# Row maxima of two score banks in one VectorE operation

**Profile.** The page is one execution under the profiler, slowest core; times in us unless marked ns, Lnnn a source line. Parts: engine busy times, 40 slices in busy tenths (PEclk is TensorE's granted clock), DMA queues, the critical chain, the costliest instruction groups (busy, mean ns, idle before and its releaser), DMA issues. The chain is left out here.

```text
span 414.0 us, 6791 instructions
## 1 busy us (share of the span) xinstructions
PE 351.6 (85%) x2375; PEld 235.9 (57%) x2375; DVE 285.6 (69%) x582; ACT 216.8 (52%) x387; POOL 202.2 (49%) x240
## 2 busy tenths in 40 slices
PE   1787999998387878899888998899998699999991
PEld 1776878877253425554545545444543587777781
DVE  4864589878579757798587985978731366868632
ACT  2656343546124754577545775567665246363450
POOL 6138255588606781567705787033222054444441
PEclk9999899999687888999999999999999999999996
DMA  8900000113642423235222453111000000101011
GB/s 257 282 2 1 0 2 0 28 27 125 221 124 64 123 93 119 66 110 171 79 80 65 121 163 100 58 41 40 4 3 0 2 1 2 51 2 51 2 52 54
DMA packets 24307, 28.79 MB, mean 70 GB/s; under 512 B 5072, under 2 KB 20432, under 8 KB 24272
## 3 DMA queue, kind: packets, MB, share of 16 engines
q1 hardware_dynamic: 24272, 28.33, 22.8%
HBM read 13.44 MB, written 11.53 MB: 60 GB/s over the span
## 5 line engine op out<-in xcount | busy, mean ns | idle before, releaser
L923 DVE TENSOR_REDUCE mneg<-bank 128x1 f32<-128x384 f32 (+3 forms) x176 | 106.7, 636 | 35.9 <-PE bank L612 35.2
L1159 ACT ACTIVATE pT<-bank 128x512 f32<-128x512 f32 x160 | 90.4, 595 | 45.7 <-PE bank L636 45.3
L1279 POOL TENSOR_TENSOR hl<-hf,hh 128x512 fp32r<-128x512 f32 (+1 forms) x48 | 64.9, 1353 | 83.1 <-ACT hh L1096 83.1
L1327 POOL TENSOR_SCALAR_AFFINE_SELECT pT<-pT 128x512 f32<-128x512 f32 x64 | 39.8, 637 | 75.9 <-ACT pT L1159 75.7
L607 PE MATMUL bank<-kst,qst 96*128 96x128 bf16 (+3 forms) x256 | 65.4, 315 | 13.1 <-DMA qst<-expand 6.9
L415 PE MATMUL bank<-xh,guh 128*128 128x512 f32 x176 | 71.1, 404 | 2.8 <-DVE hf L814 1.8
L417 PE MATMUL bank<-xl,guh 128*128 128x512 f32 x176 | 69.5, 395 | 0.0
L636 PE MATMUL bank<-qst,kst 99*128 99x512 bf16 (+3 forms) x256 | 62.0, 307 | 6.1 <-ACT pT L1159 3.7
L814 DVE SCALAR_TENSOR_TENSOR hf<-bank,s_gu,sg 128x512 f32<-128x512 f32 (+1 forms) x48 | 35.8, 745 | 40.2 <-ACT sg L1088 25.6
L1096 ACT ACTIVATE hh<-hf 128x512 fp32r<-128x512 f32 (+1 forms) x48 | 30.3, 631 | 55.1 <-DVE hf L814 48.4
L415 PE MATMUL bank<-dh,hh 128*128 128x256 f32 (+1 forms) x192 | 50.9, 298 | 8.9 <-POOL hl L1279 8.7
(11 more groups left out here) (128 smaller groups left out, 524.0 us busy)
## 6 DMA issues: line engine op xcount, KB each, us to landing
qst<-expand SPq DMA_DIRECT2D x16, 384.0 KB, 4.0
expand<-parts SPq DMA_DIRECT2D x12, 384.0 KB, 3.0
q_swap<-q_raw SPq DMA_DIRECT2D x24, 128.0 KB, 2.3
expand<-parts SPq DMA_DIRECT2D x12, 256.0 KB, 3.2
out_dram<-X SPq DMA_DIRECT2D x4, 512.0 KB, 3.2
X<-L_attn_x_dram SPq DMA_DIRECT2D x1, 1536.0 KB, 9.4
expand<-parts SPq DMA_DIRECT2D x12, 128.0 KB, 3.5
kst<-expand SPq DMA_DIRECT2D x4, 384.0 KB, 3.7
```

Source lines behind the costliest of these rows:

```text
L923: dve.tensor_reduce(mneg[:, g % 2, heads[0]:heads[-1] + 1, j], acc[:, 0:keys * len(heads)].rearrange("p (a k) -> p a k", k=keys), AX.X, AL ...
L1159: act.activation(pT[:, g % 2, i, :], p_bank[w % P_BANKS][:, :], ACT.Exp, scale=float(HD) ** -0.5).then_inc(exp_done, 1)
L1279: pool.tensor_tensor(hl[0:rows, i, :], hf[0:rows, i % 2, :], hh[0:rows, i, :].bitcast(F32), ALU.subtract).then_inc(hl_done, 1)
L1327: pool.affine_select(out=view, in_=view, compare_op=ALU.is_ge, fill=0.0, base=0, pattern=[[0, count], [1, P]], channel_multiplier=-1).then ...
```

**Timings so far.**

- median of 3 runs: 418.21 us
- profiled execution, its time: 415.7 us
- its span: 414.0 us
- granted TensorE clock, mean: 0.958
- TensorE matmul busy: 351.6 us (85%)
- VectorE busy: 285.6 us (69%), 582 instructions
- ScalarE busy: 216.8 us (52%)
- GpSimd busy: 202.2 us (49%)
- row maxima (L923): 106.7 us, 176 operations, mean 636 ns
- idle of VectorE before them: 35.9 us

**Computes.**

```python
x = x + 0.5 * ffn(layernorm(x))      # int32 weights, dequantized; hidden 704
x = x + attn(layernorm(x))
x = x + 0.5 * ffn(layernorm(x))

def attn(x):
    q, k, v = x @ Wq, x @ Wk, x @ Wv         # 16, 4 and 4 heads of 16
    q, k = rope(q), rope(k)
    scores = where(causal, (q @ k.T) / 4, finfo.min)
    return softmax(scores) @ v @ Wproj

def ffn(x):
    return (silu(x @ Wg) * (x @ Wu)) @ Wd
```

**Change tried.** The four ring banks become one PSUM tensor. Score units 1 and 2, 3 and 4, 5 and 6, 7 and 8, 9 and 10 of a slot are reduced by one VectorE operation each, issued at the even step; unit 0 stays alone. A place of the ring is left empty (None) wherever a pair would begin at an odd bank. Some jobs move: both x transposes go to one step, v goes from the end of the first slot to the start of the second, qkv by one step, and both projections go to one step.

```diff
--- before.py
+++ after.py
@@ -86,10 +86,10 @@
 
 SUMS_AT, STATS_AT, AGGR_AT, DEVIATION_AT = (1, 5), [(2, 0), (2, 2), (2, 4), (2, 6)], (2, 8), (3, 9)
 NORMALIZE_AT = [(0, 0), (0, 0), (0, 1), (0, 1)]
-X_AT = [(0, 3), (0, 5)]
+X_AT = [(0, 3), (0, 3)]
 KV_TILE, Q_TILE = 0, 1
-PROJECT_AT = [(0, 7), (1, 2), (2, 2)]
-V_AT = [(0, 10)]
+PROJECT_AT = [(0, 7), (1, 1), (2, 1)]
+V_AT = [(1, 0)]
 ROPE_AT = [[(pos + 1, i) for i in range(3)] for pos in range(TILES)]
 HIGH_AT = [(pos + 1, 4) for pos in range(TILES)]
 REST_AT = [(pos + 1, 5) for pos in range(TILES)]
@@ -97,7 +97,7 @@
 LOW_AT = [(pos + 1, 7) for pos in range(TILES)]
 
 Y_AT = [(3, 5), (3, 7)]
-PROJ_AT = [(3, 9), (3, 10)]
+PROJ_AT = [(3, 9), (3, 9)]
 
 
 
@@ -112,7 +112,8 @@
 
 JOBS = {}
 for name, places in (("x", X_AT), ("qkv", PROJECT_AT), ("v", V_AT), ("y", Y_AT), ("proj", PROJ_AT)):
-    JOBS.update({step: (name, j) for j, step in enumerate(places)})
+    for j, step in enumerate(places):
+        JOBS.setdefault(step, []).append((name, j))
 
 
 def live(b, g):
@@ -130,8 +131,24 @@
 
 
 
-RING = [(b,) + key for b in range(B + 1) for step in STEPS
-        for key in ([JOBS[step]] if step in JOBS else []) + [("s",) + step] if present(key[0], b)]
+MAXES = (UNITS_S + 1) // 2
+
+
+def ring_uses():
+
+
+    uses = []
+    for b in range(B + 1):
+        for step in STEPS:
+            for key in JOBS.get(step, []) + [("s",) + step]:
+                if present(key[0], b):
+                    if key[0] == "s" and key[2] % 2 == 1 and len(uses) % 2 == 1:
+                        uses.append(None)
+                    uses.append((b,) + key)
+    return uses
+
+
+RING = ring_uses()
 
 
 def build(nc, x, wq, wk, wv, wproj, w_gate, s_gate, w_up, s_up, w_down, s_down, rope, out):
@@ -142,7 +159,9 @@
         def sem(name):
             return ctx.enter_context(nc.semaphore(name))
 
-        bank = [ctx.enter_context(nc.psum_tensor(f"bank{i}", [P, 512], F32)) for i in range(8)]
+        ring = ctx.enter_context(nc.psum_tensor("ring", [P, S_BANKS, 512], F32))
+        bank = [ring[:, i, :] for i in range(S_BANKS)]
+        bank += [ctx.enter_context(nc.psum_tensor(f"bank{i}", [P, 512], F32)) for i in range(S_BANKS, 8)]
         gu_bank = bank[0:4]
         tr_bank = bank[4:6]
         down_bank = bank[6:8]
@@ -279,7 +298,7 @@
 
             kind, a = key[0], key[1:]
             if kind == "s":
-                return smax_done, UNITS_S * (KV * b + a[0]) + a[1] + 1
+                return smax_done, MAXES * (KV * b + a[0]) + (a[1] + 1) // 2 + 1
             if kind == "x":
                 return xl_done, KC * (b + B + 1) + a[0] + 1
             if kind == "qkv":
@@ -555,9 +574,10 @@
                 def take_bank(b, key):
                     at = RING.index((b,) + key)
                     if at >= S_BANKS:
-                        before = RING[at - S_BANKS]
-                        done, count = read_done(before[0], before[1:])
-                        pe.wait_ge(done, count)
+                        before = [use for use in RING[at % S_BANKS:at:S_BANKS] if use]
+                        if before:
+                            done, count = read_done(before[-1][0], before[-1][1:])
+                            pe.wait_ge(done, count)
 
                 def transposes(src, acc, k, ready):
                     for t in range(NT):
@@ -667,9 +687,9 @@
 
                 def iteration(b):
                     for slot, i in STEPS:
-                        key = JOBS.get((slot, i))
-                        if key and present(key[0], b):
-                            job(b, key)
+                        for key in JOBS.get((slot, i), []):
+                            if present(key[0], b):
+                                job(b, key)
                         if present("s", b):
                             scores(b, slot, i)
                         if i == MAXIMA_AT and live(b, slot - 1):
@@ -913,20 +933,25 @@
 
             def attention():
                 def row_max(b, g, i):
-                    j, heads = score_units()[i]
+                    if i % 2 == 1:
+                        return
+                    units = score_units()[max(i - 1, 0):i + 1]
+                    j, heads = units[0][0], [h for _, of in units for h in of]
                     at = KV * b + g
                     keys = P * (j + 1)
                     if i == 0:
                         dve.wait_ge(ml_done, PRIMED + max(at - 1, 0))
                     dve.wait_ge(s_ready, UNITS_S * at + i + 1)
-                    acc = ring_bank(b, ("s", g, i))
-                    dve.tensor_reduce(mneg[:, g % 2, heads[0]:heads[-1] + 1, j],
-                                      acc[:, 0:keys * len(heads)].rearrange("p (a k) -> p a k", k=keys),
+                    k = RING.index((b, "s", g, max(i - 1, 0))) % S_BANKS
+                    scores = ring[:, k:k + len(units), 0:keys * len(heads) // len(units)]
+                    if len(units) < len(heads):
+                        scores = scores.rearrange("p u (a k) -> p (u a) k", k=keys)
+                    dve.tensor_reduce(mneg[:, g % 2, heads[0]:heads[-1] + 1, j], scores,
                                       AX.X, ALU.max, negate=True).then_inc(smax_done, 1)
 
                 def split_max(b, g):
                     at = KV * b + g
-                    dve.wait_ge(smax_done, UNITS_S * (at + 1))
+                    dve.wait_ge(smax_done, MAXES * (at + 1))
                     if at >= 2:
                         dve.wait_ge(mT_ready, PRIMED + at - 1)
                     m, to = mneg[:, g % 2, :, :], mpart[g % 2]
@@ -973,9 +998,9 @@
                                     normalize_tile(b + B + 1, (b + 1) % B, t)
                         if present("s", b):
                             row_max(b, slot, i)
-                        key = JOBS.get((slot, i))
-                        if key and present(key[0], b):
-                            read_job(b, key)
+                        for key in JOBS.get((slot, i), []):
+                            if present(key[0], b):
+                                read_job(b, key)
                         if i == UNITS_S - 1 and present("s", b):
                             split_max(b, slot)
                         if i == HEADS_AT and live(b, slot - 4):
```

**After the run.** The edit cost 2.0% of the run time.

The changed kernel takes 425.98 us, median of 4 runs (424.77 to 426.61), against 417.88 us in the 4 runs of the kernel before beside it. The ratio is 1.0204 with a 95% interval of 1.0161 to 1.0248: slower by 2.0%, 8.1 us. The profiled execution took 426.13 us, its span is 424.4 us (414.0 before), the mean granted TensorE clock is 0.958 as before. In this document a ratio leaves out executions more than 1.5% above the fastest of the same kernel; medians and ranges hold all executions.

What follows compares the result with a forecast made beforehand. In attention TensorE and VectorE are both nearly full and wait alternately, so no engine alone sets the pace. 418.2 us, less 3 for fewer reductions, plus 5.5 for the ring, gives about 420.7 us, range 411 to 429.

Steps and rivals of the forecast that it cites:

- the cost that was set against the gain: In attention: ring hand-over in pairs delays TensorE by 0.35 us a slot over 16 slots, 5 to 6 us, all on the path.
- the gain: VectorE's maxima in attention: 80 of 176 reductions removed, about 0.07 us each, 5 to 6 us in all; about half counts, -3 us.
- the ring: Score banks between TensorE and VectorE: pairs freed together, less slack, skipped banks; 0.35 us a slot, 5 to 6 us.
- two steps of slack in place of three: A score bank had about three steps before its next use; a pair has about two, which must fit a 1.1 us read.
- skipped banks: Ring places skipped to keep pairs even; no size of their own, inside the 0.35 us a slot.
- jobs back to back: The two x jobs and the two projections come in a row; no size of their own, inside the 0.35 us a slot.
- VectorE's later start: VectorE starts a pair only when its second bank is full; no size of its own, inside the 0.35 us a slot.
- freeing in pairs: Four banks freed one by one become two pairs freed together; no size of its own, inside the 0.35 us a slot.
- The step of TensorE that it reckoned with: Steps of 0.95 us in attention, used to count the time before a score bank's next use.
- the split would reach TensorE: VectorE's split of four dependent operations, 0.8 us, comes beside a pair's read and now reaches TensorE.

**Why the prediction was right in its direction and too small in its size.**

The forecast was 420.7 us, in a range of 411 to 429, with slower the likeliest. Measured were 425.98 us. The side was right, but the loss was put at 2.5 us and is 8.1 us. The mis-sized term is the cost that was set against the gain, 5.5 us. With two operations in place of the wide one and everything else of the change kept, the kernel took 429.9 us beside 417.6 us for the kernel before, so the cost without the gain is some 12 us. That the sum still fell on the right side is in part luck, since that term held two parts that cost nothing and gave no price to the largest.

**Main cause.** With two banks in one operation, VectorE can't begin on the first bank before the second is full. With two operations a pair that both wait for the second bank the kernel took 429.9 us (1.0299 of before); with the same two operations in the same order, each waiting for its own bank, it took 415.1 us (0.9889), 4.1% less. No other single step of the change moved the time as much.

**What the prediction took as the cause.** It priced the ring in one lump, at 0.35 us a slot: four banks that become two pairs, freed together, with two steps of slack in place of three, skipped banks, jobs back to back, and VectorE's later start, which it named in one sentence and gave no price of its own. That TensorE would wait for banks of the ring was right: its waits for the maxima to be read rose from 27.9 to 37.9 us at weight loads and from 4.5 to 16.5 us at matmuls. What failed is the size, and the weight on freeing in pairs. With each bank read as soon as it is full and only the freeing done in pairs, the kernel took 418.9 us, against 419.9 us with each bank freed by itself: no cost. The late start had the largest one. The step of TensorE that it reckoned with, 0.95 us, lies between what the trace before shows, 0.84 us in the quiet slots (9.26 / 11) and 1.10 us over all of attention; that is not where the sum went wrong.

**How it costs.** The first bank's 0.6 us reduction used to run while TensorE wrote the second bank; now it stands behind the last scores. In the quiet slots the split of the maxima, which follows the last read at once, starts 1.26 us after the last scores were ready, not 0.72. TensorE waits 0.55 us there for the bank that unit 1 of the next slot takes, until the reduction of units 9 and 10 has ended, and a slot takes 9.74 us, not 9.26. That unit 1 needs a bank of this pair comes from the empty place behind unit 0, so late start and empty places act together here; how much the late start would cost in a ring without them was not measured. TensorE does not wait for the split of the maxima itself in either trace.

In the middle slots the delayed split falls beside GpSimd's rope operations more often: its four operations sum to 24.3 us (17.1 before), single ones of 0.17 us stretched to 1.2 us, and the reductions behind them free their banks later (one wait of TensorE of 1.77 us). The prediction saw that the split would reach TensorE, but had it at a flat 0.8 us. With the rope operations cut to 16 of 512 columns in both kernels the change stays 6.7 us above the kernel before, in place of 8.1 us. Against the kernel with each bank's own wait the distance is 1.3% with the cut and 3.2% without. So the lengthening is an addition, between a small part and more than half, and the loss does not depend on it.

**The empty places.** Their cost was folded into the 5.5 us. Measured with single reductions, the 22 empty places cost 3.8 us (419.9 against 416.1 us), which is about half of the net loss.

**Jobs back to back.** The prediction counted the two x transposes and the two projections in a row as a burden. With the moved jobs alone the kernel took 416.1 us, ratio 0.9975 with an interval that includes 1 (0.9932 to 1.0019): no burden that can be measured.

**The gain.** It was put at 3 us net out of 5 to 6 us of fixed cost, by 0.07 us for each of 80 operations. In the late-start form, one operation in place of two took the kernel from 429.9 to 426.0 us, 3.9 us, with overlapping intervals. The order of size was right.

**The sum.** By ratios to the kernel before, step by step: moved jobs -0.3%, empty places +1.0%, freeing together -0.1%, the late start together with the new place of the reductions in VectorE's list +2.4%, one operation in place of two -1.0%. These are differences along one chain of kernels, so that they add up to the measured +2.0% is no check. The +2.4% holds two effects: the new place alone, with each bank's own wait, took the ratio from 1.0057 to 0.9889, a gain of 1.7%, and the wait for the second bank from there to 1.0299, a cost of 4.1%. The single steps have up to 1% of uncertainty.

**A faster form.** The kernel with two operations a pair in the change's order, each waiting for its own bank, is 1.1% faster than the kernel before (0.9857 to 0.9920). VectorE then waits 20.4 us for scores, against 35.8 us with each reduction at its own step.

**What to carry to other kernels.**

Merging two reads into one operation saves its fixed part (some 0.07 us in a back-to-back row here), and gives up the overlap of the first read with the producer's second write (the last read ended 0.54 us later in the quiet slots here). Ask what the consumer did in the time between the two arrivals: if it could read the first buffer then, the merged form ends later by nearly a whole operation, and whoever needs the buffers next may wait for it. Price three things apart: when the reader starts, when the buffer is freed, and which places of the ring are lost to alignment; here the first cost most, the second nothing where reads were on time, and the third 3.8 us.

**What the runs showed of the hardware.**

- A VectorE reduction over two PSUM banks runs at the pace of single ones: 550 and 955 ns for 384 and 768 columns, 686 and 1225 ns for 512 and 1024, so about 1.05 ns a column and some 0.15 us fixed. Alone, two single ones cost 0.15 us more than the wide one; back to back only 0.06 (1.29 against 1.23 us).
- Casts and subtractions of 16 elements on VectorE lasted up to 1.2 us in place of 0.17 us when a GpSimd operation of some 1.27 us on two SBUF operands had started before them, and ended with it (252.99 and 252.95 us in one case). With GpSimd's operations cut to 16 columns, the sixteen splits took 11.6 us in the changed kernel in place of 24.3 us.
